# A new beginning for a layer kernel: x in one transfer, one chain for all its deviations

### What does this kernel compute?

```python
xn = _layernorm(x, axis=-1)                       # (x - mean) / sqrt(var + 1e-5)
# attention
q, k, v = (xn @ W for W in (Wq, Wk, Wv))          # 16 heads of 128
scores = q @ k.T * 128 ** -0.5                    # causal
attn = (softmax(scores) @ v) @ Wo
# feed-forward
routing_weights, _ = top_k(xn @ gate_w, 2)
h = square(relu(xn @ up_w))                       # 256 -> 1024
y = h @ down_w + (xn @ expert_weight) * routing_weights.sum(-1)
ffn = (y - mean(y)) * rsqrt(var(y) + 1e-5) * gamma + beta
out = x + attn + ffn
```

### What does the change do?

x comes in one transfer of 1 MB, whose run for each partition is 8 KB long; the weights of V are the next transfer. DVE makes the statistics of all eight tiles and one chain for all of them, in which the Newton steps are rewritten so that DVE waits nine times for a link, where the old form has eleven such waits for the first half of x alone. DVE scales six tiles and ACT two (tiles 0 and 6, by rstd and a new offset). PE turns x in pairs of tiles, one bank for a pair with both halves of the columns. After the statistics PE makes 20 more transposes of the identity. The low parts of some first weights go from POOL to DVE and others from DVE to POOL; the copies of the core's own columns (xq) go from ACT to eight transfers; the square of relu reads its first operand from PSUM. About the first 100 steps have a new order, in which the first product is v(0, 0), which needs only the first pair, and not qk(0, 0). The statistics of y later on use the same rewritten chain, on POOL.

The diff, cut to its core:

```diff
+WARM_AGAIN = 20
...
-    ("norm", 0, 0, None), ("split", 0, 0, None), ("split", 5, 0, None), ("xturn", 0, 0, 4), ("xturn", 0, 1, 5),
-    ("norm", 1, 0, None), ("split", 4, 0, None), ("split", 5, 1, None), ("split", 5, 2, None), ("split", 5, 3, None),
-    ("qk", 0, 0, 4), ("xturn", 0, 2, 6), ("xturn", 0, 3, 7), ("split", 6, 0, None), ("up", 0, 0, 5), ("own", 0, 0, None),
-    ("up", 0, 1, 4), ("qk", 0, 1, 1), ("hid", 0, 0, None), ("qk", 0, 2, 7), ("up", 0, 2, 2), ("hid", 0, 1, None),
-    ("expert", 0, 0, 0), ("hid", 0, 2, None), ("expert", 0, 1, 6), ("up", 0, 3, 2), ("expert", 0, 2, 4), ("hid", 0, 3, None),
-    ("split", 2, 0, None), ("scores", 0, 0, None), ("expert", 0, 3, 3), ("up", 1, 0, 7), ("exp", 0, 0, None),
...
+    ("norm", 0, 0, None), ("scale", 0, 3, "dve"), ("scale", 0, 4, "dve"), ("scale", 0, 2, "dve"), ("scale", 0, 1, "dve"),
+    ("split", 2, 0, "dve"), ("scale", 0, 5, "dve"), ("split", 0, 0, "pool"), ("scale", 0, 7, "dve"), ("scale", 0, 0, "act"),
+    ("scale", 0, 6, "act"), ("xturn", 0, 0, 6), ("xturn", 0, 1, 5), ("split", 5, 0, "pool"), ("split", 5, 1, "pool"), ("xturn", 0, 2, 1),
+    ("xturn", 0, 3, 7), ("v", 0, 0, 4), ("qk", 0, 0, 5), ("qk", 0, 1, 3), ("up", 0, 0, 1), ("split", 5, 2, "dve"), ("split", 4, 0, "dve"),
+    ("split", 5, 3, "pool"), ("hid", 0, 0, None), ("v", 0, 1, 6), ("qk", 0, 2, 7), ("up", 0, 1, 1), ("split", 1, 0, "pool"),
+    ("up", 0, 2, 5), ("hid", 0, 1, None), ("exp", 0, 0, None), ("expert", 0, 0, 3), ("scores", 0, 0, None), ("up", 0, 3, 6),
+    ("expert", 0, 1, 1), ("expert", 0, 2, 7), ("scores", 0, 1, None), ("hid", 0, 2, None), ("split", 6, 0, "pool"), ("v", 0, 2, 6),
+    ("v", 0, 3, 3), ("up", 1, 0, 5), ("exp", 0, 1, None), ("hid", 0, 3, None), ("qk", 1, 0, 4), ("up", 1, 1, 6), ("exp", 0, 2, None),
...
-        def deviations(engine, link, ts, others=()):
-
-
-            others = list(others)
-
-            def step(ins):
-                link(ins, others.pop(0) if others else None)
-
-            step(engine.tensor_scalar(shifted[:, ts], moments[:, ts, 1], EPS, None, ALU.add))
-            engine.tensor_scalar(rstd[:, ts].bitcast(I32), shifted[:, ts].bitcast(I32), -0.5, RSQRT_GUESS, ALU.mult, ALU.add)
-            step(engine.tensor_scalar(halved[:, ts], shifted[:, ts], -0.5, None, ALU.mult))
-            for n in range(NEWTON):
-                step(engine.tensor_tensor(tmp[:, ts], rstd[:, ts], halved[:, ts], ALU.mult))
-                step(engine.tensor_tensor(tmp[:, ts], tmp[:, ts], rstd[:, ts], ALU.mult))
-                if engine is not nc.vector:
-
-                    step(engine.tensor_scalar(tmp[:, ts], tmp[:, ts], 1.5, None, ALU.add))
-                    ins = engine.tensor_tensor(rstd[:, ts], tmp[:, ts], rstd[:, ts], ALU.mult)
-                else:
-                    ins = engine.scalar_tensor_tensor(out=rstd[:, ts], in0=tmp[:, ts], scalar=1.5, in1=rstd[:, ts], op0=ALU.add, op1=ALU.mult)
-                if n + 1 < NEWTON:
-                    step(ins)
-            return ins
+        def deviations(engine, link, ts):
+
+            r, t, u = rstd[:, ts], tmp[:, ts], tmp2[:, ts]
+
+            def times_sum(dst, a, c, b):
+
+                if engine is nc.vector:
+                    return engine.scalar_tensor_tensor(out=dst, in0=a, scalar=c, in1=b, op0=ALU.add, op1=ALU.mult)
+                link(engine.tensor_scalar(u, a, c, None, ALU.add))
+                return engine.tensor_tensor(dst, u, b, ALU.mult)
+
+            engine.tensor_scalar(halved[:, ts], moments[:, ts, 1], EPS, -0.5, ALU.add, ALU.mult)
+            link(engine.tensor_scalar(shifted[:, ts], moments[:, ts, 1], EPS, None, ALU.add))
+            link(engine.tensor_scalar(r.bitcast(I32), shifted[:, ts].bitcast(I32), -0.5, RSQRT_GUESS, ALU.mult, ALU.add))
+            link(engine.tensor_tensor(t, r, halved[:, ts], ALU.mult))
+            link(engine.tensor_tensor(t, t, r, ALU.mult))
+            engine.tensor_scalar(halved[:, ts], halved[:, ts], 1.5 ** 3, None, ALU.mult)
+            link(times_sum(shifted[:, ts], t, 5.0 / 3.0, t))
+            link(times_sum(r, shifted[:, ts], 1.25, r))
+            link(engine.tensor_tensor(t, r, halved[:, ts], ALU.mult))
+            link(engine.tensor_tensor(t, t, r, ALU.mult))
+            return times_sum(r, t, 1.5 ** 2, r)
...
-            sp.dma_start(xin[:, 0:2, :], x[:, 0:2, :]).then_inc(s_x[0], 16)
-            sp.dma_start(xin[:, 2:4, :], x[:, 2:4, :]).then_inc(s_x[1], 16)
+            sp.dma_start(xin[:, :, :], x).then_inc(s_x, 16)
+            sp.dma_start(w_raw[:, PART_V, :], w[0, PART_V]).then_inc(s_first[PART_V], 16)
             sp.dma_start(w_raw[:, 0, :], w[0, 0]).then_inc(s_first[0], 16)
-            sp.dma_start(xin[:, 4:6, :], x[:, 4:6, :]).then_inc(s_x[2], 16)
-            sp.dma_start(xin[:, 6:8, :], x[:, 6:8, :]).then_inc(s_x[3], 16)
             sp.dma_start(prob[:, 0:KT * INTER], up_w).then_inc(s_upraw, 16)
             sp.dma_start(eg_raw, eg_w).then_inc(s_eg, 16)
-            sp.dma_start(w_raw[:, PART_V, :], w[0, PART_V]).then_inc(s_first[PART_V], 16)
+            sp.dma_start(w_raw[:, 1, :], w[0, 1]).then_inc(s_first[1], 16)
             sp.dma_start(down_raw, down_w).then_inc(s_downraw, 16)
...
-            sp.wait_ge(s_xt, 4)
+            for dst, src in ((xq_hi, xT_hi), (xq_lo, xT_lo)):
+                sp.wait_ge(s_xtlo, QT)
+                for k in range(KT):
+                    own = src[:, k, :].rearrange("p (u o j) -> p u o j", o=2, j=BLOCK)[:, :, 0, :]
+                    sp.dma_start(dst[:, k, :].rearrange("p (u j) -> p u j", j=BLOCK).bitcast(F32), own.bitcast(F32)).then_inc(s_xq, 16)
+            sp.wait_ge(s_xt, QT)
...
-                        if i % 2:
-                            pool.wait_ge(s_uphi, i + 1)
-                            low(up_cols(up_lo, i), up_cols(up_raw, i), up_cols(up_hi, i)).then_inc(s_uplo_pool, 1)
+                        pool.wait_ge(s_uphi, i + 1)
+                        low(up_cols(up_lo, i), up_cols(up_raw, i), up_cols(up_hi, i)).then_inc(s_uplo_pool, 1)
...
+            pe.wait_ge(s_moments, 1)
+            for _ in range(WARM_AGAIN):
+                pe.transpose(bank(0, 0, P), ident[:, :], ident[:, :])
             for kind, n, i, where in STEPS:
                 if kind == "xturn":
                     take(where)
-                    for r in range(4):
-
-                        pe.wait_ge(s_xn, 4 * (i // 2) + r + 1)
-                        mm = pe.transpose(bank(where, r * P, P), xin[:, 4 * (i // 2) + r, (i % 2) * P:(i % 2 + 1) * P], ident[:, :])
+                    for a in range(2):
+                        by, count = made_by("scale", 0, 2 * i + a)
+                        pe.wait_ge(s_xn if by == "dve" else s_xn_act, count)
+                        for k in range(KT):
+                            mm = pe.transpose(bank(where, (k * 2 + a) * P, P), xin[:, 2 * i + a, k * P:(k + 1) * P], ident[:, :])
                     mm.then_inc(s_xt, 1)
                     free[where] = (s_xtlo, i + 1)
                 elif kind == "qk":
                     take(where)
                     pe.wait_ge(s_wlo[n % 2], n // 2 + 1)
+                    if n == 0:
+                        pe.wait_ge(s_xtlo, QT if i else QT // 2)
...
-                    hi(xT_hi[:, i % 2, (i // 2) * BANK:(i // 2 + 1) * BANK], bank(where)).then_inc(s_xthi, 1)
-                elif kind == "own":
-
-                    for dst, src, made in ((xq_hi, xT_hi, s_xthi), (xq_lo, xT_lo, s_xtlo)):
-                        act.wait_ge(made, 4)
-                        for k in range(KT):
-                            own = src[:, k, :].rearrange("p (u o j) -> p u o j", o=2, j=BLOCK)[:, :, 0, :]
-                            hi(dst[:, k, :].rearrange("p (u j) -> p u j", j=BLOCK), own.bitcast(F32)).then_inc(s_xq, 1)
+                    hi(xT_hi[:, :, i * 2 * P:(i + 1) * 2 * P], bank(where).rearrange("p (k n) -> p k n", k=KT)).then_inc(s_xthi, 1)
+                elif kind == "scale" and where == "act":
+
+                    act.wait_ge(s_offset, 1)
+                    act.activation(xin[:, i, :], xin[:, i, :], ACT.Identity, bias=offset[:, i:i + 1], scale=rstd[:, i:i + 1]).then_inc(s_xn_act, 1)
...
-                        for t in range(QT):
-                            x_statistics(t)
-                        take_moments(0, QT)
-
-                        dve.wait_ge(s_moments, 1)
-                        others = [None] * 4 + [lambda t=t: x_statistics(t) for t in range(QT, NT)] + [lambda: take_moments(QT, NT)]
-                        link(deviations(dve, link, slice(0, QT), others))
-                    else:
-                        dve.wait_ge(s_rstd, 1)
-                    for t in range(n * QT, n * QT + QT):
-                        dve.tensor_scalar(xin[:, t, :], xin[:, t, :], moments[:, t, 0:1], rstd[:, t:t + 1], ALU.subtract, ALU.mult).then_inc(s_xn, 1)
-                elif kind == "split" and n == UP:
-                    if i % 2 == 0:
+                    dve.wait_ge(s_x, 16)
```

(81 more changed lines are left out.)

24 lines of the change are left out of this document (12 added, 12 removed).

### What did one profiled run look like?

How to read it: one execution, slowest core, us unless ns; L and a number is a source line. 1 busy time by engine, 2 the same in 40 slices (tenths; PEclk the granted TensorE clock), 3 DMA queues, 4 the chain that set the end, 5 groups by cost and what they waited for, 6 DMA issues and landing times.

```text
span 304.8 us, 5451 instructions; the slowest of 8 cores (302.4 to 304.8 us)
## 1 busy us (share of the span) xinstructions
PE 290.2 (95%) x1812; PEld 262.6 (86%) x1812; DVE 227.4 (75%) x478; ACT 186.7 (61%) x385; POOL 171.0 (56%) x197
## 2 busy tenths in 40 slices
PE   7169999999999999999999999999999999999995
PEld 8049999998888989898989898989898989898994
DVE  0877865668787958787878786858686868586775
ACT  1158554656765758576756676677667666666651
POOL 1484652535958695829581958195819471746010
PEclk9756999999999999999999999999999999999999
DMA  6961011045546253625362535253725261415201
GB/s 84 364 224 71 1 37 34 1 110 133 137 118 187 78 142 106 178 53 150 88 191 55 150 87 173 68 135 103 179 66 129 79 163 43 124 45 153 54 3 69
DMA packets 23916, 33.28 MB, mean 109 GB/s; under 512 B 4560, under 2 KB 20304, under 8 KB 23632
## 3 DMA queue, kind: packets, MB, share of 16 engines
q1 hardware_dynamic: 21648, 25.58, 30.9%
q0 software_dynamic: 2240, 7.34, 9.1%
HBM read 12.72 MB, written 0.52 MB: 43 GB/s over the span
## 4 chain that ended last, share of the span: by engine, by line
PE 87%; POOL 4%; DVE 3%; DMA 2%; issue 1%; ACT 1%; DVEq 0%; SPq 0%; ACTq 0%
PE ps L451 83%; DMA xin_or_acc_y<-x 2%; PE ps L579 2%; POOL up_or_pT L390 2%; DVE xin_or_acc_y L746 1%; POOL w_lo L390 1%; DVE stats L719 1%; PE ps L545 1%; PE ps L467 1%; POOL tmp L319 0%; DVE rstd L325 0%; ACT up_or_pT L600 0%; POOL w_raw L387 0%; ACT prob_or_up_raw L677 0%; DVE moments L729 0%
## 5 line engine op out<-in xcount | busy, mean ns | idle before, releaser
L390 POOL TENSOR_TENSOR w_lo<-w_raw,w_hi 128x512 fp32r<-128x512 f32 x32 | 41.4, 1296 | 41.6 <-ACT w_hi L600 41.5
L390 POOL TENSOR_TENSOR up_or_pT<-xq_eg_or_moved,up_or_pT 128x512 fp32r<-128x512 f32 (+2 forms) x42 | 41.9, 1021 | 32.6 <-ACT up_or_pT L600 32.5
L806 DVE CUSTOM_DVE_ANT_0 ps<-ps,mask 128x256 f32<-128x256 f32 (+1 forms) x64 | 52.4, 834 | 6.7 <-PE ps L451 5.7
L677 ACT ACTIVATE prob_or_up_raw<-ps,neg_max 128x256 f32<-128x256 f32 (+1 forms) x64 | 50.6, 790 | 9.8 <-DVE neg_max L806 9.8
L390 POOL TENSOR_TENSOR up_or_pT<-down_or_moved,up_or_pT 128x512 fp32r<-128x512 f32 (+2 forms) x42 | 42.2, 1019 | 18.0 <-ACT up_or_pT L600 17.9
L600 ACT ACTIVATE qk_hi<-ps 128x512 fp32r<-128x512 f32 x48 | 28.7, 598 | 32.3 <-PE ps L451 30.9
L761 DVE TENSOR_TENSOR qk_lo<-ps,qk_hi 128x512 fp32r<-128x512 f32 x32 | 22.0, 688 | 25.0 <-ACT qk_hi L600 25.0
L451 PE MATMUL ps<-xT_lo,w_hi 128*128 128x512 f32 x96 | 38.3, 399 | 0.7 <-DVE xT_lo L754 0.7
L451 PE MATMUL ps<-xT_hi,w_hi 128*128 128x512 f32 x96 | 38.4, 400 | 0.0
L451 PE MATMUL ps<-xT_hi,w_lo 128*128 128x512 f32 x96 | 38.3, 399 | 0.0
L451 PE MATMUL ps<-w_lo,xT_hi 128*128 128x256 f32 x128 | 37.4, 292 | 0.0
(11 more groups left out here) (100 smaller groups left out, 665.5 us busy)
## 6 DMA issues: line engine op xcount, KB each, us to landing
xq_eg_or_moved<-blocks_or_down_raw SPq DMA_DIRECT2D x128, 80.0 KB, 2.4
down_or_moved<-blocks_or_relu SPq DMA_DIRECT2D x112, 80.0 KB, 2.1
w_raw<-w POOLq DMA_DIRECT2D x28, 256.0 KB, 3.6
xin_or_acc_y<-x SPq DMA_DIRECT2D x4, 256.0 KB, 7.7
w_raw<-w SPq DMA_DIRECT2D x4, 256.0 KB, 11.6
prob_or_up_raw<-up_w SPq DMA_DIRECT2D x1, 1024.0 KB, 10.2
blocks_or_down_raw<-down_w SPq DMA_DIRECT2D x1, 1024.0 KB, 13.3
xin_or_acc_y<-x_own SPq DMA_DIRECT2D x1, 512.0 KB, 3.0
```

The costliest lines, as they stand in the source:

```text
L390: return pool.tensor_tensor(dst, raw, high.bitcast(F32), ALU.subtract)
L677: act.activation(prob_at(i), sc_cols(i), ACT.Exp, bias=neg_max[:, at:at + 1], scale=-1.0, accum_out=prob_sum[:, at:at + 1]).then_inc(s_exp, 1)
L806: dve.tensor_tensor_reduce(out=sc_cols(i), in0=sc_cols(i), in1=mask[:, S - 2 * P * (i + 1):S], scale=1.0, scalar=MASKED, op0=ALU.add, op1= ...
```

### How long did it take before?

| | before |
|---|---|
| median of three runs | 307.15 us |
| the profiled execution's own time | 306.64 us |
| its span on the slowest core | 304.8 us |
| busy share of the span: PE, DVE, ACT, POOL | 95%, 75%, 61%, 56% |
| share of PE in the chain of work that ended last | 87% |
| granted TensorE clock, mean of the slowest core | 0.972 |
| PE's WARM_UP | 1.52 to 7.94 us |
| first statistics of x on DVE | from 5.93 us |
| six matmuls of the first key product, at granted clock 0.50 | 17.31 to 20.21 us |
| PE busy without a gap to speak of | from 24.17 us to the end |
| granted clock, in steps of 1 us | 1.00 to 11 us, 0.63 from 11 to 12, 0.50 from 12 to 28 |

### What did the forecast say?

The prediction took PE to bound the kernel, its steady work beginning 5.8 us sooner, less 1.4 us for the first key product: 307.15 - 4.4 = about 302.8 us, plus 0.3 us for short waits, so 303.1 us, between 300.9 and 306.0 us.

### Faster or slower?

Change in run time: -2.5%.

The kernel after the change takes 299.9 us (median of four runs, 299.18 to 300.77), the kernel before 307.24 us beside it: a ratio of 0.9754, with a 95% interval of 0.9732 to 0.9777. That is 7.3 us or 2.5% faster, outside the predicted range of 300.9 to 306.0 us. Some runs, one of before at 340.66 us among them, were longer with some cores at a lower granted clock, and the ratios and the medians given for the experiments leave them out.

A forecast was written before the change was run, and what follows sets the result against it.

The forecast's parts named there:

- the main mechanism: PE bounds the kernel almost without gaps from 24.17 us; what counts is when its steady work begins and how much is left.
- the time at which x lands: At the start, all of x was estimated to be in at 9.3 us, judged by the transfers before.
- the half clock: PE's first 4.03 us of steady work at half clock cost about 2 us before; nearly the same was expected after.
- 9.1 us had been forecast: From x in at 9.3 us through statistics, aggregates, chain, scalings, split and xT_lo to the first product at about 18.4 us.
- The 4.4 us of the forecast: Gain at PE's start: 5.8 us sooner than 24.17 us, less about 1.4 us for the first key product not yet done.
- The second half waits for POOL's chain: Before the change, this wait and a scaling of 4.27 us against 1.38 us kept PE's steady work from beginning sooner.
- the slow scaling: Scaling x's second half took 4.27 us before; the change was to remove it, with four scalings counted at 1.4 us.
- 0.3 us for waits behind the start: Allowance of 0.3 us for short waits, added to the sum of about 302.8 us.
- The strongest way to the other side: In the first 60 us PE waits for splits, hidden parts or copies of its columns; with a late transfer, 307.8 us.

### Why was the prediction wrong?

The kernel became 7.3 us faster, 307.2 to 299.9 us, where 303.1 us and at best 300.9 us were forecast. The direction and the main mechanism held: PE is busy almost without a gap once its steady work begins, and the change makes that begin sooner. **The main cause of the measured outcome is that this start moved from 22.5 to 24.6 us over the cores to 15.0 to 17.2 us (middle 23.6 to 15.7 us), with PE at full clock there, and that PE hardly waits afterwards; the middle of the spans fell by 7.0 us.** On the slowest cores the start moved by 9.2 us, 24.17 to 14.97 us, of which 6.3 us reach the end. Two things carry the start: x is in sooner, and DVE scales the tiles while POOL is idle. A third keeps its gain: with an equally early start but the old order the kernel took 303.0 us, 3.5 us more by the ratios.

The steps of the prediction that failed are two terms of its sum: the time at which x lands, and the half clock, which it left in place.

- **The landing of x was mis-sized.** The prediction took 9.3 us for all of x, from transfers between which weights stood. It was in at 6.1 us on the slowest core and at 6.1 to 7.8 us on all. From there the sum was good: 8.85 us were measured from landing to the first product, 9.1 us had been forecast. So on the slowest core the first product came at 14.97 and not at 18.4 us: 3.4 us missed, 3.2 us of them in the landing. Not the size of the transfer but the place in the queue seems to make it: with x in four transfers ahead of all weights the statistics ended as soon (8.5 to 10.6 us, against 8.8 to 10.5 us); with 256 KB of weights between the halves of the four, in the kernel before with one chain, they ended at 9.4 to 13.2 us.
- **The clock was wrong too.** The prediction said that the 20 extra transposes change nearly nothing and that the first four microseconds run at 0.50, as before, at a cost of about 2 us. They ran at 1.00 on every core. The transposes, 2.4 us of PE work, leave idle times of 0.9 and 0.4 us ahead of the tiles on the slowest core. With them taken out one core was idle for 6.1 us, and the clock fell to 0.50 on all cores (0.64 on the mean from 16 to 20 us on the slowest). Even then the products ran at half clock for only 0 to 2.6 us, for the clock was back by 19 us. So the transposes were worth 0.6 us by the ratios and 1.1 us by the medians (301.0 against 299.9 us), with intervals that overlap. The Trainium skill, page "TensorE: Matmul & The Clock Gate", section "What's actually happening", has the clock follow how busy PE has recently been, with the low level as the resting one; the traces agree, with 0.50 after the pause of 6.1 us.
- **What the two terms were worth.** On a core that has x late, at 7.75 us, the first product begins at 17.21 us, 1.2 us before the forecast, and no wait for copies follows. The 4.4 us of the forecast, these 1.2 us and the 2.0 us of clock make 7.6 us; its span is 7.7 us below that of the slowest core before (304.8 to 297.1 us). On the core that has x first, 3.4 and 2.0 us are to be added to the 4.4 us, and the wait for copies (2.15 us) and the half clock behind it (1.7 us) take 3.9 us back: 5.9 us against 6.3 us measured. So the sooner landing on that core brought nothing to the end; the cores with x at 6.1 to 6.4 us have spans of 295.7 to 298.5 us, those with x at 7.4 to 7.8 us spans of 296.9 to 297.4 us.
- **"The second half waits for POOL's chain" was the smaller part of the reason.** DVE did stand for the end of that chain, but only for 0.8 to 1.3 us over the cores. With this chain taken out alone, and all of x on one DVE chain, the ratio to the kernel before was 0.998: the first half then waits for the late tiles, and PE's steady work began no sooner (middle 23.5 against 23.6 us). What made the second four scalings slow (4.27 us against 1.38 us for the first four) was that POOL split weights at the same time. The prediction read the two numbers and dropped the slow scaling from its sum, rightly, but without saying why it would go: in a kernel with one chain and the old order they still took 4.2 us. The change cures it by order, with POOL's splits behind the scaling. With three POOL subtractions that nothing needs put beside the scaling in the kernel after, four scalings took 3.78 instead of 1.37 us and the kernel 301.9 instead of 299.9 us.
- The Trainium skill, page "SBUF — State Buffer", section "Who interferes with whom", says that DVE and GpSimd share a pair of ports, which tensor_scalar on SBUF can take in its fast mode and which one instruction holds to its end. The timelines agree with this: 0.34 us alone, about 1 us or more beside POOL. That the ports are the reason was not measured here by itself.
- **What the new order does had no term.** The sum allowed 0.3 us for waits behind the start and did not say what keeps them so short; 0.4 to 2.4 us were measured over the cores. The old order with one transfer, one chain, the transposes and all scalings first still took 303.0 us (0.9868), though its first product was as early as on a core of the kernel after (17.3 and 17.2 us): PE then waited 3.5 us more for splits, the turned x and maxima, there 0.4 us. About 3.5 us of the gain lie in this last part, which holds V's product first, the turning in pairs, splits moved between DVE and POOL, two tiles scaled on ACT, the copies of xq by transfer and not on ACT, the shorter chain (the scaling begins 2.76 us behind the statistics, with the old chain 3.02 us) and the square read from PSUM. Which of these carries it was not taken apart.
- **What was feared did come, in part.** The strongest way to the other side was that PE would wait for splits or for the transferred copies of its own columns. It waits 2.15 us for the copies on the slowest core, and the clock then falls to 0.50 for 3 us, on that core alone. With x in four transfers again this wait grew to 4.35 us and the kernel to 303.5 us, although the statistics of x ended no later. So the single transfer pays, by 3.6 us, and not by an earlier x; that it does so through the loads, which leave more to be done when the copies come (5.3 against 5.8 MB moved by 24 us on the slowest cores), fits the rows but was not tested by itself.

### What carries over to other kernels?

When a short instruction on DVE takes three times as long in one place as in another, look at what POOL does beside it before looking at what it waits for, and move the work of the one that isn't on the path. In a beginning that is bound by loads, ask for each transfer what stands between it and the first use, for with 256 KB of weights between its halves the statistics of x were complete some 2 us later, while moving the chain to another engine gave nothing by itself. After moving the start forward, read the waits again: here the next one was for copies issued behind the loads, and the cores that had x 1.4 us sooner than the others ended no sooner. And read more than the slowest core: here it was the one that started first.

### What did the runs show of the hardware?

The same collision has a second place in the kernel before. The square of relu, with both operands in SBUF, took 4.45 us instead of 0.69 us beside a long split on POOL (the row merges it with the next one, 5.05 us for both):

```profile
27.03 4.62 POOL L390 TENSOR_TENSOR down_or_moved<-blocks_or_down_raw,down_or_moved 128x2048 fp32r<-128x2048 f32 x1 [4.37 <-ACT down_or_moved L600]
27.75 5.05 DVE L777 TENSOR_TENSOR blocks_or_relu<-blocks_or_relu 128x512 f32<-128x512 f32 x2 [1.87 <-ACT blocks_or_relu L660]
```

In the kernel after, an instruction of DVE with one operand in PSUM runs through the same split at full speed:

```profile
35.61 4.62 POOL L399 TENSOR_TENSOR down_or_moved<-blocks_or_down_raw,down_or_moved 128x2048 fp32r<-128x2048 f32 x1 [0.51 <-ACT down_or_moved L614]
...
37.22 0.69 DVE L778 TENSOR_TENSOR v<-ps,v 128x512 fp32r<-128x512 f32 x1 [1.31 <-ACT v L614]
```

All eight squares, whose first operand is now in PSUM, took 0.69 us each (0.691 to 0.693 us; before 0.678 to 4.445 us). Not expected either: copies of 256 KB within SBUF took 6.0 and 7.3 us from issue to landing while the loads still ran, against 2.1 and 2.5 us for the 80 KB moves later in the kernel.
